# An eight-core recurrent block with cross-attention: two channel-mix products in three fp32r terms, the ones of the query rows by a DMA, another order of products beside the scan

## Chip, cores and metric

One Trainium2 chip, 8 cores, one program on all of them. The metric is the device time of the slowest core in microseconds (us). Each core has five engines with a queue each: TensorE (PE; its weight loads are shown as PEld), VectorE (DVE), ScalarE (ACT), GpSimd (POOL) and SyncE (SP). Engines wait for each other only by semaphores, and each works its own queue strictly in order. SP and ACT also issue DMAs.

## The reference, cut to what matters

Two layers over x (4, 512, 512) with a context (4, 1024, 512). The first is a recurrent block (token mixing with a data-dependent decay w) and then a channel mix:

```python
x5 = xn[:, :, None] + sx[:, :, None] * (maa_stack + xxx)        # five mixes of a token with the one before
w = exp(-exp(time_decay + tanh(x5[:, :, 1] @ decay_w1) @ decay_w2))
r, k, v = x5[:, :, 3] @ Wr.T, x5[:, :, 0] @ Wk.T, x5[:, :, 2] @ Wv.T;  g = silu(x5[:, :, 4] @ Wg.T)
def step(s, rkvw):                                              # 32 heads, a state of 16 x 16 each
    a = k_t[:, :, :, None] * v_t[:, :, None, :]
    out = einsum('bhk,bhkd->bhd', r_t, u * a + s)
    return (a + w_t[:, :, :, None] * s, out)
...
x = x + att * g @ Wo.T
xn2 = _ln(x, ln2_w, ln2_b);  sx2 = _token_shift(xn2, state[:, i0])
xk = xn2 + sx2 * ffn_maa_k;  xr = xn2 + sx2 * ffn_maa_r
rr = sigmoid(xr @ ffn_Wr.T)                                      # "receptance"
kk = square(relu(xk @ ffn_Wk.T))
x = x + rr * (kk @ ffn_Wv.T)                                     # "value"
```

The second is attention of 16 heads of 32 over the layer-normed context, with its output added behind a tanh gate:

```python
Q = hidden @ Wq.T;  K = a @ Wk.T;  V = a @ Wv.T;  attn = softmax(Q K^T * scale)
return hidden + tanh(gate) * ((attn @ V) @ Wo.T)
```

## The kernel before

Two cores share a batch element; each does 256 of its 512 tokens (OWN is 257, with the token ahead) and the state in front of them. Activations lie with channels on the 128 partitions in ET = 4 tiles, so a 512 x 512 product is 16 multiplications of a 128 x 128 weight tile with 256 or 257 columns. There is no scheduler: every queue is written out by hand, engine by engine, and its order is the program's.

**The scan** (NU = 32 steps u, two state columns each). DVE forms kv and scans it (`kv_pair`, `scan_pair`); POOL multiplies the state with r into a ring of six buffers rs; PE sums two steps at a time (`sum_pairs`). The products that don't depend on the scan are spread over its steps: `TASKS` lists them in PE's order, a few lines of arithmetic deal their pieces out to the steps, and task n writes PSUM bank 4 + n % 3, so it waits until the task three places ahead has been read. "decay", "later" and "total" make the decay products of the tokens ahead of the core's own, "values" and "keys" their v and k, "bonus" the u term, "gate" g, "rows" the attention's values, four at a time. ACT reads the results in the same order, with further work behind some tasks (`BEHIND`): the layer norm's last step on a context tile ("context"), and roundings to fp32r ("context high", "value weight", "key weight"). POOL subtracts the rounded from the whole ("low") at the step that `LOW_AT` gives.

**Three terms.** The attention's key and value products are already done so: a weight W and an input x are each split into high (rounded to fp32r) and low (the rest), and high x high + low x high + high x low are summed in PSUM (`three_parts`, L1405 to L1407). All other products are fp32, of which the profile shows two MATMUL records for one multiplication.

**Behind the scan** follow, each waiting for the one before: the heads' norm, product Wo, the second layer norm, the channel mix and the attention. PE fills the waits with the 32 chunks of the key product (`key_fill`; a chunk is three multiplications of 512 columns); `K_FILL` says how many are done by each of seven places. The channel mix on PE is fWk (L1297, one input tile after the other, so it begins when the first tile of xk is there), fWr and fWv (both L1286, one output tile after the other). ACT takes relu and, for rr, tanh; DVE the square and the sum into x3. PE then multiplies x3 with Wq (L1626), and begins the scores (L1648).

**Rows for the scores.** k_rows and q_rows are the operands of the scores: 96 rows hold high, high and low parts of 32 channels of a head, row 96 holds ones against a mask row, row 97 the row maxima against -1. POOL sets rows 96 and 97 of q_rows to one by a MEMSET (L667) when fWr is done, and counts rows_set. SP copies the keys into k_rows for one group of four heads after the other, 12 DMAs of 128 KB and one of the mask row each (L541, L544).

Of the kernel before, what the change touches and what calls it, by code (L numbers as in the profile page):

```python
# [85 lines left out]
def shape_constants():  # L86
# [9 lines left out]
    for n in range(ND):  # L96
        for h in range(HT):
# [28 lines left out]
TASKS = [("bonus", 0), ("decay", 0), ("values", 0), ("decay", 1), ("later", 0), ("total", 0), ("bonus", 1),  # L126
         ("later", 1), ("bonus", 2), ("bonus", 3), ("values", 1), ("keys", 0), ("keys", 1), ("gate", 0), ("gate", 1),
         ("gate", 2), ("state", 0), ("gate", 3), ("rows", 0), ("rows", 1), ("rows", 2), ("rows", 3), ("rows", 4),
         ("rows", 5), ("rows", 6), ("rows", 7), ("carried", 0), ("carried", 1)]
# [28 lines left out]
LOW_AT = {("context", 0): 12, ("context", 1): 13, ("context", 2): 15, ("context", 3): 15, ("context", 4): 16,  # L158
          ("context", 5): 18, ("context", 6): 19, ("context", 7): 20, ("value weight", 0): 4, ("value weight", 1): 6,
          ("value weight", 2): 7, ("value weight", 3): 8, ("key weight", 0): 25, ("key weight", 1): 26,  # L160
          ("key weight", 2): 27, ("key weight", 3): 27, ("receptance", 0): 22}
KEYS_READ_AT, STATE_READ_AT = (12, 13), 17
BONUS_OUT_AT = (9, 10, 11, 13)
# [4 lines left out]
BEHIND = {("values", 0): [("value weight", 0), ("value weight", 1)],  # L168
          ("decay", 1): [("value weight", 2), ("value weight", 3)], ("total", 0): [("context", 4)],
          ("later", 1): [("context", 5), ("context", 6)], ("values", 1): [("context", 7)],  # L170
# [27 lines left out]

PAIRED, AHEAD = 2, 2
# [4 lines left out]
K_FILL = [2, 5, 7, 10, 13, 16, 24]  # L204
# [16 lines left out]
def layer(nc, ctx, a, out_dram):  # L221
# [46 lines left out]
    W_high = {n: at(f"high_{n}", pS + SLOT * s, [P, ET, E], F32R) for n, s in (("Wv2", 5), ("Wk2", 3))}  # L268
    W_low = {n: at(f"low_{n}", pS + SLOT * s, [P, ET, E], F32R) for n, s in (("Wv2", 0), ("Wk2", 2))}
# [54 lines left out]
    rr = at("rr", pH, [P, ET, Q])  # L324
    x3 = at("x3", pV + 1032 * 5, [P, ET, Q])
# [10 lines left out]
    maskf = at("maskf", places["maa1"], [1, S2], F32R)  # L336
    mask8 = at("mask8", places["maa2g"], [1, S2], U8)
# [11 lines left out]
    Q_ONES = G  # L349
# [40 lines left out]
    xk_ready, xr_ready = sem("xk_ready"), sem("xr_ready")  # L390
# [6 lines left out]
    mask_made, rows_set = sem("mask_made"), sem("rows_set")  # L397
# [3 lines left out]
    late_added = sem("late_added")  # L401
    pv_done, added, summed, sum_inverted = sem("pv_done"), sem("added"), sem("summed"), sem("sum_inverted")
# [60 lines left out]
    def _(sp):  # L463
# [49 lines left out]
        sp.wait_ge(lr_gate_filled, 1)  # L513
        load(mask8[:], a["mask"], x_own_loaded)
# [7 lines left out]
        load_weight("fWr")  # L522
        for i in (12, 13, 14, 15):
            spread_chunk(i)
# [9 lines left out]
        def place_keys(g):  # L534


            sp.wait_ge(rows_set, g + 1 + (g == G - 1))
# [38 lines left out]
    def _(pool):  # L576
# [65 lines left out]
        pool.wait_ge(k_masked, 1)  # L642
# [44 lines left out]
    def _(act):  # L687
# [1147 lines left out]
```

## Time and profile before

| | |
|---|---|
| median of 3 runs | 269.92 us (269.84 to 270.2) |
| the profiled execution, its own time | 269.73 us |
| its span, core 5 (all cores: 265.9 to 267.9) | 267.9 us |
| busy PE / PEld / DVE / ACT / POOL | 244.3 / 168.3 / 205.1 / 115.2 / 130.4 us |
| granted TensorE clock, mean of the core | 0.999 |

The span is the time from the first to the last instruction of the slowest core; 1.8 us of the execution's time lie around it. Matmuls are pipelined, so a MATMUL row's duration overlaps the next one's; the spacing of starts tells what one costs. In the timelines a row may hold several instructions (x8), its duration then running from the first start to the last end.

### The profile page before, as it was taken

To read this page: it belongs to the slowest core of one execution; us is meant where nothing else is said; L and a number is where in the kernel's file an instruction comes from. 1 tells how busy PE (TensorE), PEld (TensorE's weight loads), DVE (VectorE), ACT (ScalarE), POOL (GpSimd) and SP (SyncE) were. 2 spreads that over 40 slices of the span, in tenths; PEclk is the share of its full clock that TensorE was granted. 3 is DMA by queue.
4 is the path that set the end of the run, shared out by engine and by line. 5 is a ranking of instruction groups with operands and counts; after the bars stand their busy time and mean duration, and the time that the engine had idled before them with its cause. 6 is when DMAs were issued, how large, how long until landed. Compare 5 with 4: busy or idle time off the path is not lost.

```text
span 267.9 us, 4071 instructions; the slowest of 8 cores (265.9 to 267.9 us)
## 1 busy us (share of the span) xinstructions
PE 244.3 (91%) x1478; PEld 168.3 (63%) x1478; DVE 205.1 (77%) x356; ACT 115.2 (43%) x211; POOL 130.4 (49%) x96
## 2 busy tenths in 40 slices
PE   0698998999999999999999899997988999998995
PEld 0554657885534777676568688884745555665663
DVE  2597897899799999898563786049889786879873
ACT  2377404595640812413350453107416455557540
POOL 1000541068797999999654000310017979688000
PEclk9999999999999999999999999999999999999999
DMA  6999996299998484200840786684036600000002
GB/s 129 260 300 330 301 292 189 79 265 333 245 273 214 108 246 130 78 2 0 313 157 2 191 204 137 143 199 158 0 79 139 141 2 0 3 0 2 2 2 78
DMA packets 17380, 38.35 MB, mean 143 GB/s; under 512 B 2782, under 2 KB 4735, under 8 KB 16976
## 3 DMA queue, kind: packets, MB, share of 16 engines
q1 hardware_dynamic: 16768, 36.51, 49.5%
q10 hardware_dynamic: 592, 1.59, 1.9%
q8 instruction: 12, 0.20, 0.3%
q14 instruction: 8, 0.07, 0.1%
HBM read 29.87 MB, written 1.06 MB: 115 GB/s over the span
## 4 chain that ended last, share of the span: by engine, by line
PE 72%; DVE 10%; DMA 4%; issue 3%; SPq 3%; ACT 2%; POOL 2%; POOLq 1%; ACTq 1%; DVEq 0%
PE bank L1286 16%; PE bank L1405 6%; PE bank L1648 5%; PE bank L1297 5%; PE bank L1406 5%; PE bank L1407 5%; DMA ctok<-in_ctok 4%; PE bank L1671 3%; PE bank L1418 3%; PE bank L1691 3%; SPq L465 3%; DVE mx L1206 3%; PE bank L1493 3%; PE bank L1714 3%; PE bank L1482 3%
## 5 line engine op out<-in xcount | busy, mean ns | idle before, releaser
L1206 DVE TENSOR_REDUCE mx<-bank 128x1 f32<-128x512 f32 x64 | 41.8, 685 | 8.5 <-PE bank L1648 7.7
L933 ACT ACTIVATE pt<-bank 128x1024 f32<-128x1024 f32 x32 | 31.5, 1024 | 25.0 <-PE bank L1671 24.2
L1054 DVE TENSOR_TENSOR_SCAN st<-bank,kv 128x256 f32<-128x256 f32 x64 | 40.3, 673 | 2.0 <-POOL rs L653 2.0
L653 POOL TENSOR_TENSOR rs<-st,r_sb 128x514 f32<-128x514 f32 x32 | 37.9, 1193 | 3.5 <-DVE st L1054 1.8
L1648 PE MATMUL bank<-k_rows,q_rows 97*128 97x512 f32 x64 | 26.6, 446 | 6.1 <-DVE mx L1206 3.4
L684 POOL TENSOR_TENSOR acc<-acc,pt 128x1024 f32<-128x1024 f32 x12 | 29.0, 2416 | 2.3 <-ACT pt L933 1.5
L1044 DVE TENSOR_TENSOR kv<-vb,bank 128x512 f32<-128x512 f32 x32 | 21.7, 682 | 3.4 <-DMA vb<-v_rows 1.3
L1648 PEld LDWEIGHTS bank<-k_rows,q_rows 97*128 97x128 f32 x64 | 11.5, 187 | 17.3 <-issue 8.9
L1671 PE MATMUL bank<-q_rows,k_rows 98*128 98x256 f32 x128 | 18.8, 288 | 1.2 <-ACT pt L933 0.8
L1671 PEld LDWEIGHTS bank<-q_rows,k_rows 98*128 98x128 f32 x128 | 17.3, 190 | 2.9 <-ACT pt L933 1.4
L589 POOL TENSOR_TENSOR mix_value<-mix_value,xn 128x512 f32<-128x512 f32 x3 | 3.5, 1150 | 30.1 <-DVE mix_recept L993 30.1
L1691 PE MATMUL bank<-pt,vals 128*32 128x256 f32 x256 | 17.1, 385 | 0.0
L667 POOL MEMSET q_rows<- 2x4096 f32 x1 | 3.5, 3508 | 27.9 <-PE bank L1286 27.9
L670 POOL MEMSET k_rows<- 2x4096 f32 x1 | 3.5, 3510 | 24.5 <-PE bank L1407 24.5
L851 ACT ACTIVATE k_part<-bank 128x512 fp32r<-128x512 f32 x8 | 4.7, 598 | 23.7 <-PE bank L1407 20.1
L1405 PE MATMUL bank<-c_high,high_Wk 128*128 128x512 f32 x32 | 14.3, 446 | 0.0
L1405 PE MATMUL bank<-high_Wv,c_high 128*128 128x512 f32 x32 | 13.4, 420 | 0.0
L820 ACT ACTIVATE vals<-bank 128x512 f32<-128x512 f32 x8 | 4.8, 598 | 20.1 <-PE bank L1407 20.1
L1407 PE MATMUL bank<-c_high,low_Wk 128*128 128x512 f32 x32 | 12.5, 392 | 0.0
L1406 PE MATMUL bank<-c_low,high_Wk 128*128 128x512 f32 x32 | 12.5, 392 | 0.0
L1406 PE MATMUL bank<-low_Wv,c_high 128*128 128x512 f32 x32 | 12.5, 391 | 0.0
L1407 PE MATMUL bank<-high_Wv,c_low 128*128 128x512 f32 x32 | 12.5, 390 | 0.0
(216 smaller groups left out, 544.3 us busy)
## 6 DMA issues: line engine op xcount, KB each, us to landing
vb<-v_rows SPq DMA_DIRECT2D x16, 512.0 KB, 9.3
k_rows<-k_part SPq DMA_DIRECT2D x48, 128.0 KB
ctok<-in_ctok SPq DMA_DIRECT2D x2, 1024.0 KB, 10.4
w_Wv<-in_Wv SPq DMA_DIRECT2D x2, 1024.0 KB, 14.6
w_Wk<-in_Wk SPq DMA_DIRECT2D x2, 1024.0 KB, 16.2
c<-in_cT SPq DMA_DIRECT2D x2, 1024.0 KB, 17.0
w_Wo<-in_Wo SPq DMA_DIRECT2D x2, 1024.0 KB, 6.5
w_Wr<-in_Wr SPq DMA_DIRECT2D x1, 1024.0 KB, 18.8
```

Of the source, the lines that this page charges most:

```text
L653: pool.tensor_tensor(rs[:, u % NRS], st[:, u % 2], r_sb[:, u // NPAIR, :].unsqueeze(1).to_broadcast([P, PAIR, OWN]), ALU.mult).then_inc(rs ...
L684: pool.tensor_tensor(acc[g % 2][:], before[:], pt[step % NPT][:], ALU.add).then_inc(added, 1)
L933: act.activation(pt[step % NPT][:].rearrange("p (e j) q -> p e (j q)", e=2), bank[:, e:e + 2, :], ACT.Exp, scale=SCALE).then_inc(exp_done, 1)
L1054: ins = dve.tensor_tensor_scan(st[:, u % 2, i, 1:OWN], bank[:, WPS + m // 2, m % 2 * KV:(m % 2 + 1) * KV], kv[:, u % 2, i, :], 0.0, ALU.mu ...
L1206: dve.reduce_max(mx[:, g % 2, i % HALF, n:n + 1], bank[:, tile % 2, :], AX.X).then_inc(scores_read, 1)
L1286: ins = pe.matmul(to, lhsT, rhs, start=(n == 0), stop=(n == len(pairs) - 1))
L1405: pe.matmul(to, high, moving_high, start=start, stop=False)
L1406: pe.matmul(to, high, moving_low, start=False, stop=False)
L1407: return pe.matmul(to, low, moving_high, start=False, stop=stop)
L1648: pe.matmul(bank[:, tile % 2, :], q_rows[0:MASK_ROW + 1, g, j, qt * P:(qt + 1) * P], k_rows[g][0:MASK_ROW + 1, j, h * L:(h + 1) * L], star ...
L1671: ins = pe.matmul(bank[:, EXP + 2 * (step % 2) + j // 2, j % 2 * Q:(j % 2 + 1) * Q], k_rows[g][:, j, kt * P:(kt + 1) * P], q_rows[:, g, j, ...
L1691: ins = pe.matmul(bank[D1 * j:D1 * (j + 1), att_bank(g), 0:Q], vals[:, kt, g * P + D1 * j:g * P + D1 * (j + 1)], pt[step % NPT][:, j, :], ...
```

## The change

1. **Order beside the scan.** In `TASKS` both decay products and both "later" products stand ahead of the value products, with "bonus" 1 and 2 between them; eight multiplications of the identity that stood ahead of the first "later" product are dropped. `BEHIND` and `LOW_AT` move the roundings along: the first two tiles of Wv2 are now rounded behind decay 1 and later 0, and three of the four "key weight" lows now come at step 28 (before: 26, 27, 27).
2. **fWr and fWv in three terms.** ACT makes the high parts and DVE the low parts, of weight and input: 16 instructions on each that were not there. The weight's parts for fWr are made early, ahead of the first key chunk's reading on ACT and behind the gating on DVE; all others in the channel mix.
3. **K_FILL** is [2, 5, 7, 11, 14, 18, 24] for [2, 5, 7, 10, 13, 16, 24].
4. **The ones of q_rows.** POOL's MEMSET goes. ACT issues a DMA from the tile `ones` to rows 96 and 97, after fWv (the rows' memory now holds split weights until then). PE's first scores wait for it.
5. Some semaphores are merged, and the load of the mask comes behind that of fWr.

```diff
-TASKS = [("bonus", 0), ("decay", 0), ("values", 0), ("decay", 1), ("later", 0), ("total", 0), ("bonus", 1),
-         ("later", 1), ("bonus", 2), ("bonus", 3), ("values", 1), ("keys", 0), ("keys", 1), ("gate", 0), ("gate", 1),
+TASKS = [("bonus", 0), ("decay", 0), ("decay", 1), ("later", 0), ("bonus", 1), ("later", 1), ("bonus", 2),
+         ("total", 0), ("values", 0), ("values", 1), ("keys", 0), ("keys", 1), ("gate", 0), ("gate", 1),
...
-BEHIND = {("values", 0): [("value weight", 0), ("value weight", 1)],
-          ("decay", 1): [("value weight", 2), ("value weight", 3)], ("total", 0): [("context", 4)],
+BEHIND = {("decay", 1): [("value weight", 0)], ("later", 0): [("value weight", 1)],
+          ("later", 1): [("context", 4), ("context", 5)], ("total", 0): [("context", 6)],
...
-        pool.wait_ge(fr_filled, ET // 2)
-        pool.memset(q_rows[MASK_ROW:NR].bitcast(F32), 1.0).then_inc(rows_set, 1)
...
+        for t in range(ET):
+            ffn_weight_high("fWr", t)
         act.wait_ge(st_ready, NU)
...
+        key_parts(1, 1)
         act.preload_act_table(ACT.Tanh)
-        key_parts(1, 1)
+        act.wait_ge(xkr_ready, 2 * ET)
+        for t in range(ET):
+            ffn_input_high("fWr", t, xr)
...
+        ffn_weight_high("fWv", 0)
+        for t in range(ET):
+            act.wait_ge(kk_ready, t + 1)
+            ffn_input_high("fWv", t, kk)
+            if t < ET - 1:
+                ffn_weight_high("fWv", t + 1)
...
+        act.wait_ge(fv_filled, ET)
+        act.dma_start(q_rows[MASK_ROW:NR].bitcast(F32).rearrange("r g j (n p) -> r (g j n) p", p=P),
+                      ones[0:NR - MASK_ROW, :].unsqueeze(1).to_broadcast([NR - MASK_ROW, G * GH * QT, P])).then_inc(q_ones_set, 16)
...
+        for t in range(ET):
+            ffn_weight_low("fWv", t)
+            ffn_input_low("fWv", t, kk)
...
-            if (n, t) == (0, 0):
-                keep_multiplying(8)
...
+            if m == 0:
+                pe.wait_ge(f_low_made, FFN.index(n) * ET + t + 1)
+                pe.wait_ge(x_low_made, FFN.index(n) * ET + t + 1)
+            return three_parts(to, tile_of(W_high[n], t, m), tile_of(W_low[n], t, m), x_high[n][:, t, :], x_low[n][:, t, :],
+                               t == 0, t == ET - 1)
```

PE's queue from the first decay product to the "total" products (w_dec_63 with dec is a decay product, mix_value a value product, pre_e with con or ones a "later" product, vec with pre_e a total, rs a sum), before:

```order
L1286 MATMUL bank<-w_dec_63,dec 128x512
L1474 MATMUL bank<-w_Wv,mix_value 128x512 x4
L1286 MATMUL bank<-w_dec_63,dec 127x512
L1343 MATMUL bank<-ident 128x128 x8
L1467 MATMUL bank<-pre_e,con 128x512
L1467 MATMUL bank<-pre_e,ones 128x512
L1286 MATMUL bank<-vec,pre_e 128x1 x8
```

and now, with what each waits for:

```order
L1335 MATMUL bank<-w_dec_63,dec 128x512 [waits r_read]
L1335 MATMUL bank<-w_dec_63,dec 127x512 [waits r_read]
L1514 MATMUL bank<-pre_e,con 128x512 [waits pe_ready,bonus_read]
L1514 MATMUL bank<-pre_e,ones 128x512
L1335 MATMUL bank<-bonus_sb,con 128x257 [waits bonus_in,pe_ready]
L1514 MATMUL bank<-pre_e,con 127x512 [waits pe_ready]
L1335 MATMUL bank<-bonus_sb,con 128x257 [waits bonus_in,pd_ready]
L1335 MATMUL bank<-vec,pre_e 128x1 [waits pe_ready,bonus_read]
L1335 MATMUL bank<-vec,pre_e 128x1 x7
L1521 MATMUL bank<-w_Wv,mix_value 128x512 [waits pd_ready]
```

The value product and the eight identities no longer stand between the decay products and the "later" product that needs them.

ACT's queue at the same place (high_Wv is a rounded tile of Wv2, pre_e the exponential of a decay product, pre_k that of a "later" product, att a bonus), before:

```order
L806 ACTIVATE pre_v<-bank,vec 128x512
L756 ACTIVATE high_Wv_76<-w_Wv_64 128x512 x2
L797 ACTIVATE pre_e<-bank 127x512
L756 ACTIVATE high_Wv_76<-w_Wv_64 128x512 x2
L801 ACTIVATE pre_k<-bank 128x512
```

and now:

```order
L805 ACTIVATE pre_e<-bank 127x512
L764 ACTIVATE high_Wv_76<-w_Wv_64 128x512
L809 ACTIVATE pre_k<-bank 128x512
L764 ACTIVATE high_Wv_76<-w_Wv_64 128x512
L824 ACTIVATE att<-bank 128x257
L809 ACTIVATE pre_k<-bank 127x512
```

A rounding of Wv2, which needs that weight's load, now stands ahead of the read of each of the first two "later" and bonus results.

ACT's queue from the second layer norm's table load to the first query part, now (before it held, of these, k_part_148 twice, kk, rr and q_part):

```order
L900 ACT_TABLE_LOAD
L871 ACTIVATE xr_high<-xr 128x256 x4
L859 ACTIVATE k_part_148<-bank 128x512 x2
L908 ACTIVATE kk<-bank 128x256 x4
L867 ACTIVATE high_fWv<-w_fWv 128x512
L871 ACTIVATE kk_high<-kk 128x256
L867 ACTIVATE high_fWv<-w_fWv 128x512
L917 ACTIVATE rr<-bank 128x512 x2
L933 DMA q_rows<-ones 2x32x128
L922 ACTIVATE q_part<-bank 128x256
```

## Rows read from the trace of the kernel before

**Rows 1.** The page's part 4, the chain that ended last: shares by engine.
```profile
PE 72%; DVE 10%; DMA 4%; issue 3%; SPq 3%; ACT 2%; POOL 2%; POOLq 1%; ACTq 1%; DVEq 0%
```

**Rows 2.** Timeline of PE, scan's start: start us, us, engine line op out<-in xcount.
```profile
60.82 3.60 PE L1474 MATMUL bank<-w_Wv,mix_value 128*128 128x512 f32 x8
...
65.11 1.95 PE L1343 MATMUL bank<-ident 128*128 128x128 f32 x16
66.90 1.02 PE L1467 MATMUL bank<-pre_e,con 128*128 128x512 f32 x2
```

**Rows 3.** Timeline of ACT, scan's start.
```profile
61.02 0.60 ACT L797 ACTIVATE pre_e<-bank 128x512 f32<-128x512 f32 x1
64.45 0.69 ACT L806 ACTIVATE pre_v<-bank,vec 128x512 f32<-128x512 f32 x1 [2.84 <-PE bank L1474]
65.04 1.14 ACT L756 ACTIVATE high_Wv<-w_Wv 128x512 fp32r<-128x512 f32 x2
```

**Rows 4.** Load of Wv2: SP's timeline; w_Wv's two loads to landing.
```profile
51.06 0.94 SPq L465 DMA_DIRECT2D w_Wv<-in_Wv  x1
...
DMA to landing us min/median/max: 13.9/14.6/15.2
```

**Rows 5.** Timelines of POOL and PE at the scan's end.
```profile
120.72 2.54 POOL L620 TENSOR_TENSOR low_Wk<-w_Wk,high_Wk 128x512 fp32r<-128x512 f32 x2
125.87 2.35 POOL L653 TENSOR_TENSOR rs<-st,r_sb 128x514 f32<-128x514 f32 x2 [0.30 <-DVE st L1054]
129.95 0.64 PE L1418 MATMUL bank<-rs,con 128*32 128x257 f32 x8
```

**Rows 6.** Timelines of PE and DVE from product Wo to xk; idle in brackets.
```profile
139.08 7.18 PE L1297 MATMUL bank<-att,w_Wo 128*128 128x257 f32 x32 [0.48 <-DVE att L1137]
151.67 0.70 PE L1286 MATMUL bank<-sum,mean_w 128*128 128x257 f32 x2 [0.85 <-DVE sum L1143]
156.68 0.48 DVE L1170 SCALAR_TENSOR_TENSOR xk<-sx,vec,xn 128x256 f32<-128x256 f32 x1
```

**Rows 7.** Timeline of PE, channel mix to first scores.
```profile
157.68 7.07 PE L1297 MATMUL bank<-xk,w_fWk 128*128 128x256 f32 x32
164.58 7.07 PE L1286 MATMUL bank<-xr,w_fWr 128*128 128x256 f32 x32
171.49 7.07 PE L1286 MATMUL bank<-kk,w_fWv 128*128 128x256 f32 x32
178.39 3.63 PE L1626 MATMUL bank<-x,w_Wq 128*128 128x256 f32 x16
181.89 0.70 PE L1648 MATMUL bank<-k_rows,q_rows 97*128 97x512 f32 x2
```

**Rows 8.** One fp32r multiplication of 256 columns: chain; the page's weight-load group.
```profile
201.99 0.95 PE bank L1671 x8
...
L1671 PEld LDWEIGHTS bank<-q_rows,k_rows 98*128 98x128 f32 x128 | 17.3, 190 | 2.9 <-ACT pt L933 1.4
```

**Rows 9.** Timeline of DVE, channel mix.
```profile
159.64 1.67 DVE L1173 SCALAR_TENSOR_TENSOR xr<-sx,vec,xn 128x256 f32<-128x256 f32 x4
162.07 1.29 DVE L1118 TENSOR_TENSOR k_part<-bank,k_part 128x512 fp32r<-128x512 f32 x2 [0.16 <-ACT k_part L851]
163.96 1.66 DVE L1180 TENSOR_TENSOR kk<-kk 128x256 f32<-128x256 f32 x4 [0.60 <-ACT kk L887]
```

**Rows 10.** DMAs with few or small pieces: SP, ACT; the page's part 6.
```profile
156.33 0.73 SPq L544 DMA_DIRECT2D k_rows<-maskf  x1
161.44 1.09 ACT L851 ACTIVATE k_part<-bank 128x512 fp32r<-128x512 f32 x2 [3.62 <-DMA k_rows<-maskf]
...
q_rows<-q_part SPq DMA_DIRECT2D x12, 64.0 KB, 2.0
c_rows<-c_stats ACTq DMA_DIRECT2D x1, 8.0 KB, 7.8
```

**Rows 11.** Engines' busy us, PEclk, DMA share, GB/s of one stretch.
```profile
176.00:180.00 4.00, 4.00 (x20) 3.42 (x19) 1.78 (x5) 0.00 (x0) 0.00 (x0) 1.00 0.95 212
```

More of the change, by code:

```diff
@@ L193 @@
 N_PLACED = 16 * (3 * GH + 1)
+FFN = ["fWr", "fWv"]
+SPLIT_ORDER = ["Wv2", "Wk2"] + FFN
 PAIRED, AHEAD = 2, 2
@@ L202 @@
 N_KEYS = G * HALF
-K_FILL = [2, 5, 7, 10, 13, 16, 24]
+K_FILL = [2, 5, 7, 11, 14, 18, 24]
 N_LAID = 2
@@ L267, in layer @@
     W = {n: at(f"w_{n}", pS + SLOT * s, [P, ET, E]) for s, names in enumerate(SLOTS) for n in names}
-    W_high = {n: at(f"high_{n}", pS + SLOT * s, [P, ET, E], F32R) for n, s in (("Wv2", 5), ("Wk2", 3))}
-    W_low = {n: at(f"low_{n}", pS + SLOT * s, [P, ET, E], F32R) for n, s in (("Wv2", 0), ("Wk2", 2))}
+    W_high = {n: at(f"high_{n}", pS + SLOT * s, [P, ET, E], F32R) for n, s in (("Wv2", 5), ("Wk2", 3), ("fWv", 0))}
+    W_high["fWr"] = at("high_fWr", places["maa1"], [P, ET, E], F32R)
+    W_low = {n: at(f"low_{n}", pS + SLOT * s, [P, ET, E], F32R) for n, s in
+             (("Wv2", 0), ("Wk2", 2), ("fWr", 1), ("fWv", 5))}
     c = at("c", places["c"], [P, ET, S2])
@@ L324, in layer @@
     rr = at("rr", pH, [P, ET, Q])
+    x_high = {"fWr": at("xr_high", pM + 10256, [P, ET, Q], F32R),
+              "fWv": at("kk_high", pV + 1032 * 4, [P, ET, Q], F32R)}
+    x_low = {"fWr": at("xr_low", pM + 1032, [P, ET, Q], F32R),
+             "fWv": at("kk_low", pM, [P, ET, Q], F32R)}
     x3 = at("x3", pV + 1032 * 5, [P, ET, Q])
@@ L512, in _ @@
         load(x2[:], a["xT"], x_own_loaded)
-        sp.wait_ge(lr_gate_filled, 1)
-        load(mask8[:], a["mask"], x_own_loaded)
+        sp.wait_ge(low_filled, ET + 1)
         for i in (6, 7):
@@ L522, in _ @@
         load_weight("fWr")
+        load(mask8[:], a["mask"], x_own_loaded)
         for i in (12, 13, 14, 15):
@@ L730, in _ @@
         act.wait_ge(c_summed, N_ASIDE)
-        act.activation(c_back[:], c_stats[:, first:KT, 0], ACT.Copy, scale=-E ** -0.5).then_inc(c_centred, 1)
-        act.wait_ge(c_centred, 1)
+        act.activation(c_back[:], c_stats[:, first:KT, 0], ACT.Copy, scale=-E ** -0.5).then_inc(c_summed, 1)
+        act.wait_ge(c_summed, N_ASIDE + 1)
         act.preload_act_table_set(LOG_EXP)
@@ L1010, in _ @@
         for t in range(ET):
[L1011 removed]
+            dve.wait_ge(low_filled, ET + 1)
             mix_of(GATE, t, t, gate_mix_read)
@@ L1180, in _ @@
             dve.tensor_tensor(kk[:, m, :], kk[:, m, :], kk[:, m, :], ALU.mult).then_inc(kk_ready, 1)
+        for t in range(ET):
+            ffn_weight_low("fWv", t)
+            ffn_input_low("fWv", t, kk)
         for m in range(ET):
@@ L1611, in _ @@
         for m in range(ET):
-            ins = rows(bank[:, 4 + m // 2, m % 2 * Q:(m % 2 + 1) * Q], [(tile_of(W["fWr"], t, m), xr[:, t, :]) for t in range(ET)])
+            for t in range(ET):
+                ins = ffn_product(bank[:, 4 + m // 2, m % 2 * Q:(m % 2 + 1) * Q], "fWr", t, m)
             if m % 2 == 1:
                 ins.then_inc(fr_filled, 1)
-        pe.wait_ge(*weight_loaded("fWv"))
-        pe.wait_ge(kk_ready, ET)
         for m in range(ET):
-            rows(bank[:, m, 0:Q], [(tile_of(W["fWv"], t, m), kk[:, t, :]) for t in range(ET)]).then_inc(fv_filled, 1)
+            for t in range(ET):
+                ins = ffn_product(bank[:, m, 0:Q], "fWv", t, m)
+            ins.then_inc(fv_filled, 1)
         def query_product(g, t):
```

91 lines of the change are left out of this document (52 added, 39 removed).

## The prediction, made before the changed kernel ran

> **What bounds the kernel now.** I read first the chain that ended last, by engine [rows 1]: 72% of it is PE, so what counts is when PE's queue moves on, and another engine only where PE waits for it. Then I read the timelines around the three places that the change touches. At the scan's start PE runs without a gap from the value product into the eight identities and the "later" products [rows 2]. At the scan's end POOL's last state product finishes at 125.87 + 2.35 = 128.2, and PE, which has key chunks to do, sums it only at 129.95 [rows 5]: PE sets the end, and POOL has 1.7 us in hand. In the channel mix PE's three products start 6.9 us apart with no idle time in the rows, and the first scores begin 3.5 us after product Wq does [rows 7]. DVE's and ACT's idle time there is not on the path.
>
> **Part 1, two products in three terms.** Each fp32 product now takes 171.49 - 164.58 = 6.91 us and 178.39 - 171.49 = 6.90 us [rows 7], 0.43 us for each of 16 multiplications. After, each has 48 fp32r multiplications of 256 columns. The trace has this form in the second scores: eight in 0.95 us, 0.119 us each [rows 8] (98 rows of the array are in use there, not 128; I take the price over, and bound it below by 256 columns at 2.4 GHz, 0.107). So 48 x 0.119 = 5.7 us, 1.2 us less for each product, 2.4 us in all; by the lower bound 1.8 each, 3.5 in all. From above, a multiplication of 128 rows could cost more than one of 98; I see no reason in the rows, and 10% more would take back 1.1 us.
>
> The Trainium skill has a rule against this: "TensorE: Matmul & The Clock Gate", section "The mechanism", says that a weight load overlaps a running multiplication only when it goes to another row group. By it each multiplication would bear its load, which the profile gives as 190 ns [rows 8], and a product would take 48 x (0.107 + 0.19) = 14.3 us. The trace doesn't agree: the row of 0.119 us has a load ahead of each multiplication, all in the same rows.
>
> What must be ready for it: the parts. For fWr, xr is complete at 159.64 + 1.67 = 161.3 [rows 9]. ACT rounds four tiles of 256 columns (at most the 0.57 us each of a 512 column tile [rows 3], and I take 0.3 to 0.4), DVE subtracts them at 1.66 / 4 = 0.42 us [rows 9], behind one key part of 0.6 us. So the parts are there at about 163.6. Behind them stand ACT's and DVE's two parts of key group 2, of which fWr's bank needs the first: 0.6 us more on DVE, 164.3, against fWk's end at about 164.4. So the cover, fWk, is used up nearly to the end: I put 0.1 us of wait here. If xr's split took ACT the full 0.57 us each, it would be 0.7 us.
>
> For fWv: relu is done near 165.2, the squares (four in 1.66 us [rows 9]) near 166.4. DVE then has four pairs of a 512 column (0.65, half of the 1.29 for two [rows 9]) and a 256 column subtraction (0.42): 4.3 us, done at 170.7. ACT's pairs (0.57 + 0.4) run from 165.2 and end at 169.1, ahead of DVE. fWr on PE ends at 164.5 + 5.7 = 170.2, and fWv wants its fourth input tile only after nine multiplications, at 171.3. The cover holds with 0.5 us to spare, so no wait; with multiplications at 0.107 us the need comes at 170.6, and 0.1 us of the extra gain is lost. ffn_weight for fWr costs nothing: ACT idles before the first key part, and DVE's four subtractions (2.6 us) behind the gating end ahead of Wo's first output (Wo runs 7.18 us [rows 6]). Without that cover they would cost their 2.6 us.
>
> **Part 2, K_FILL.** One more chunk (3 x 0.23 = 0.69 us) stands ahead of Wo, where PE idled 0.48 us [rows 6]: Wo is 0.2 us later. Another fills the 0.85 us of idle time ahead of the variance [rows 6], at no cost. Two fewer stand ahead of fWk: xk's first tile is ready at 156.68 + 0.48 = 157.16 [rows 6], with Wo's 0.2 at about 157.4, and PE will idle for it and start at 157.5 against 157.68 [rows 7]. Net gain 0.2 us.
>
> **Part 3, the order beside the scan.** The eight identities are 66.90 - 65.11 = 1.8 us of PE's time [rows 2]. All other pieces are the same, so PE is 1.8 us ahead, less what it now waits. The first wait is for the second exponential: the decay products now end at 60.82 + 0.86 = 61.7 (two records of 0.43 us each; the value product's eight take 3.6 us with the last one's tail [rows 2]); ACT, done with pre_e 0 at 61.62 [rows 3], needs to 62.35: 0.7 us of idle time. "later" 0 ends at 64.1. The next wait is not seen in the diff: ACT's queue now has the rounding of Wv2's first tile ahead of the read of "later" 0. Wv2's load is issued at 51.06 and takes at least 13.9 us to land [rows 4], so 64.96, and before it was first used at 65.04 [rows 3]. So ACT stands still from 62.35 to 65.0, rounds (0.57), reads "later" 0 until 66.2, rounds again, and reads bonus 1 until 67.1. On PE, bonus 2 waits for the first of these reads (0.7 us idle) and "total" for the second (0.45 us). The idle time is 0.7 + 0.7 + 0.45 = 1.85 us against 1.8 us removed: nothing is left. I take 0.0.
>
> POOL's lows of Wv2 wait for the same roundings, which delays the scan's fifth step by up to 0.8 us; DVE is ahead of PE by 3 us at the scan's end, so I count nothing for it. At the scan's end three lows of Wk2 (1.27 us each, 2.54 for two [rows 5]) now stand together behind step 28, so POOL's last product ends near 129.0 instead of 128.2: under PE's 129.95, 0.9 us in hand. So even a PE that gained its 1.8 us would give back all beyond 0.9 here. Bounds of part 3: a gain of 0.9 us, a loss of 0.5 us if a read falls one place later.
>
> **Part 4, the ones.** The MEMSET was done well ahead of need. Now ACT issues a DMA when fWv is done, and PE's first scores wait. From fWv's end (171.49 + 7.07 = 178.56) to the first scores at 181.89 [rows 7] lie 3.3 us, which stay. Beyond that the DMA is on the path, and so is all behind it: DVE runs without a gap from the first maximum on. How long it takes no row shows: 2 rows in 64 pieces of 512 bytes. From below 2.0 us, a 64 KB copy into the same tile in a quiet stretch; from above 7.8 us, ACT's own store of 8 KB in small pieces while loads fill the engines; the nearest is the mask row's copy, 16 KB, 161.44 - 156.33 = 5.1 us, in the same traffic of key copies but last in its queue [rows 10]. That traffic stays where it is (SP is bound by its own 0.6 us per issue), with a DMA share of 0.95 around 178 [rows 11]. I take 4.5 us, between the last two bounds of this kind but nearer to the 5.1: 0.1 + 4.5 - 3.3 = 1.3 us of wait. The ends are no wait and 4.6 us.
>
> The Trainium skill's "DMA: Bandwidth & Descriptors", section "Queues, rings and completion order", says that a DMA's semaphore increment is ordered behind every earlier write of its DMA engine, across queues. By it the ones would count as landed only after key copies in front of them, which speaks for the busy row and against the quiet one.
>
> **Sum.** Scan 0.0; K_FILL -0.2; wait ahead of fWr +0.1; fWr and fWv -2.4; the ones +1.3: -1.2 us. Against the profiled execution's own 269.73 us this is 268.5; the median of the runs lies 0.2 above it, so 268.7.
>
> **The rivals.** (a) *The ones land in time*: the quiet row holds, the wait is 0, and the time is 267.4. For it: 32 KB is little. Against: the DMA share of 0.95. (b) *The ones land late*: with the 7.8 us of ACT's small store, 4.6 us of wait, 269.9 - 2.5 + 4.6 = 272.0. It decides the sign from a landing of 3.3 + 2.5 = 5.8 us on, 0.7 above the mask row's; this is the case on the other side. (c) *The scan also gains*, because Wv2 lands earlier or ACT reads sooner: 0.9 us by POOL's limit, 267.8 with the ones as forecast. Against: the landing is read from a row. (d) *The scan loses*: a later read costs 0.5 us, 269.2. (e) *The gain is eaten by waits for the parts*: ACT's rounding at 0.57 us a tile and DVE's pairs at 1.3 us make up to 1.5 us, and with the ones nothing is left: 270.2, no change. Against: the durations above. (f) *The loads don't overlap*: two products of 14.3 us, 15 us slower, 285; by the trace hardly possible.
>
> **How the numbers follow.** The forecast (wait for the ones of 0.5 to 2.2 us) 0.45; (a) 0.22; (b) 0.12; (c) 0.06; (d) 0.06; (e) 0.08; (f) 0.01. About 0.2%, 0.5 us, is what a measurement of this kernel can tell from no change. Faster by more: the forecast all but its upper end (0.38), (a), (c), half of (d): 0.70. Within: 0.07 of the forecast, half of (d), (e)'s middle: 0.14. Slower: (b), part of (e), (f): 0.16. The range goes from 266.6, (a) with multiplications at 0.107 us, to 270.8, which takes in (e) and the first third of (b).
>
> **What would show it.** Right: in the new trace the fWr and fWv products start 5.7 us apart; ACT idles from about 62.4 to 65.0 and PE has about 1.8 us of idle time between 61 and 68; the key product's first chunks and the last sum are where they were, at 129.9; PE idles 1 us ahead of fWk; PE waits 1.3 us for the ones at about 179.4. Wrong: more than 0.3 us of idle time ahead of fWr or fWv, a last sum away from 129.9 by more than 0.5, or a landing far from 4.5 us, which moves the time one for one.

## The result, and the profile after

The changed kernel takes 268.81 us (median of 20 runs, 266.6 to 301.2) against 269.83 (269.1 to 270.6) beside it: ratio 0.994, interval 0.992 to 0.9959. By this ratio it is faster, by 0.4 to 0.8%. The forecast of 268.7 is nearly met, but by a sum of errors. In some executions cores of a die ran at a granted clock of about 0.81 over most of the time (on two chips in 44 of 83 executions of kernels with the new products, and in 4 of 61 of the others); the ratios and the table below leave these out, and the ratios also what took over 1.5% longer than the quickest of its kernel. Six executions of the changed kernel, of 270.8 to 275.1 us, are left out in this way (three of code_16 and one of ident_back below), each with a core whose clock fell for a while. With them, 19 executions, the median is 268.6 (0.995 of before's) and the mean 269.5 (0.999), and neither is clear of the scatter. So the gain is shown for executions without the deepest falls, and these take most of it back.

The new runs scatter over 8 us, those of before over 1.5. The cores of the profiled execution show why. View: span and mean granted clock of each core.

```profile
core 0: 266.2 us, clock 1.000
core 1: 262.4 us, clock 1.000
core 2: 267.5 us, clock 0.987
core 3: 264.0 us, clock 1.000
core 4: 263.2 us, clock 1.000
core 5: 264.9 us, clock 1.000
core 6: 270.1 us, clock 0.979
core 7: 264.7 us, clock 1.000
```

A core that keeps 2.4 GHz is 2 to 3 us shorter than before's (core 5: 264.9 for 267.9); two cores that fell to 1.2 GHz for a while are 3 to 6 us longer than these, and the slowest core is the metric. So two things are to be explained, the 3 us of a core that keeps its clock, and the falls. I compare core 5 of both, clock 1.000 now.

Timeline of PE and of ACT after, scan's start (answers to [rows 2, 3]; start us, us, engine line op, idle before and what ended it):

```profile
59.75 1.88 PE L1335 MATMUL bank<-w_dec,dec 65*128 65x512 f32 x4
62.41 1.10 PE L1514 MATMUL bank<-pre_e,con 128*128 128x512 f32 x2 [0.78 <-ACT pre_e L805]
63.35 1.02 PE L1514 MATMUL bank<-pre_e,ones 127*128 127x512 f32 x2
64.21 0.60 PE L1335 MATMUL bank<-bonus_sb,con 128*128 128x257 f32 x2
64.64 1.02 PE L1514 MATMUL bank<-pre_e,con 127*127 127x512 f32 x2
65.50 0.60 PE L1335 MATMUL bank<-bonus_sb,con 128*128 128x257 f32 x2
```
```profile
61.67 0.60 ACT L805 ACTIVATE pre_e<-bank 127x512 f32<-127x512 f32 x1 [0.26 <-PE bank L1335]
64.07 0.63 ACT L764 ACTIVATE high_Wv<-w_Wv 128x512 fp32r<-128x512 f32 x1 [1.80 <-DMA w_Wv<-in_Wv]
64.61 0.58 ACT L809 ACTIVATE pre_k<-bank 128x512 f32<-128x512 f32 x1
```

The wait for the second exponential is there (0.78 us). The two further waits of the forecast are not: Wv2 landed at 64.07, and on the other cores at 60.8 to 64.7 or before ACT asked for it. The end of the scan, POOL and then PE (answers to [rows 5]):

```profile
120.80 3.76 POOL L630 TENSOR_TENSOR low_Wk<-w_Wk,high_Wk 128x512 fp32r<-128x512 f32 x3
124.52 2.35 POOL L663 TENSOR_TENSOR rs<-st,r_sb 128x514 f32<-128x514 f32 x2
127.16 1.20 POOL L663 TENSOR_TENSOR rs<-st,r_sb 128x514 f32<-128x514 f32 x1 [0.28 <-DVE st L1084]
```
```profile
128.89 0.64 PE L1467 MATMUL bank<-rs,con 128*32 128x257 f32 x8
```

POOL ends at 128.36, hardly later than before's 128.2 (129.0 was forecast), and the last sum comes 1.1 us sooner, not at the same place. From Wo to the first scores (answers to [rows 6, 7]):

```profile
138.08 7.11 PE L1346 MATMUL bank<-att,w_Wo 128*128 128x257 f32 x32
156.59 7.14 PE L1346 MATMUL bank<-xk,w_fWk 128*128 128x256 f32 x32 [0.84 <-DVE xk L1214]
...
163.39 0.47 PE L1454 MATMUL bank<-xr_high,high_fWr 128*128 128x256 f32 x1
163.69 0.28 PE L1455 MATMUL bank<-xr_low,high_fWr 128*128 128x256 f32 x1
163.81 0.28 PE L1456 MATMUL bank<-xr_high,low_fWr 128*128 128x256 f32 x1
...
169.27 0.28 PE L1454 MATMUL bank<-kk_high,high_fWv 128*128 128x256 f32 x1
...
174.93 0.81 PE L1680 MATMUL bank<-x,w_Wq 128*128 128x256 f32 x3
...
179.12 0.69 PE L1702 MATMUL bank<-k_rows,q_rows 97*128 97x512 f32 x2 [0.56 <-DVE q_rows L1246]
```
```profile
175.12 1.29 ACTq L933 DMA_DIRECT2D q_rows<-ones  x1
```

The rows are 0.119 us apart, and the two products take 5.88 and 5.66 us. The first scores name DVE as releaser, which had written its first part at 177.7 already; what came last is the ones' DMA, about 3.9 us behind its issue.

Four stretches by the spacing of starts, before and after, median of the cores that keep their clock: scan, from product Wr to the first head mean, 78.4 and 77.8 us (core 5 78.29 and 77.43, the shortest 78.25 and 77.24). Head mean to fWk 27.15 and 27.14. fWk to Wq 20.72 and 18.34. Wq to first scores 3.47 and 4.13.

Now a fall. Core 6 after, windows of 2 us: busy us of PE, PEld, DVE, ACT, POOL, then PEclk, DMA share, GB/s:

```profile
196.00:198.00 2.00, 1.87 (x10) 0.93 (x8) 1.47 (x4) 0.00 (x0) 0.44 (x1) 1.00 0.47 105
198.00:200.00 2.00, 1.41 (x3) 0.53 (x3) 2.00 (x4) 0.60 (x1) 2.00 (x1) 1.00 0.22 47
200.00:202.00 2.00, 1.51 (x8) 1.51 (x9) 0.99 (x2) 0.44 (x1) 1.07 (x1) 0.69 0.48 109
202.00:204.00 2.00, 1.55 (x5) 0.79 (x4) 1.16 (x2) 1.50 (x2) 0.36 (x1) 0.50 0.82 178
```

PE's next row after the thin stretch, the first second scores, and the part of the DMA view of 197.2 to 197.6 us that counts packets by queue:

```profile
200.49 1.88 PE L1725 MATMUL bank<-q_rows,k_rows 98*128 98x256 f32 x8 [0.68 <-DMA q_rows<-mt]
```
```profile
q8 instruction: 1, 0.02, 23.2%
q1 hardware_dynamic: 29, 0.02, 15.8%
```

The maxima's DMA (mt) landed 3.2 us behind its issue at 197.29, and 3.8 on core 2; on the other six, PE went on 2.4 us behind it without a wait. On both a 16 KB packet of the instruction queue q8 was moving just then, on the others it came 4.1 to 5.9 us behind the issue, and before 7.5 us or more. So one kind of fall has a late DMA ahead of it. The experiments found a second, commoner one.

### The profile page after: what moved, and what is told of

It is laid out like the page before. It is cut to its first block, busy times and chain, and to the rows that moved or that the text cites. A ratio compares the mean times of both kernels' runs of the same rounds, so it can differ in the third digit from the quotient of the medians.

```text
span 270.1 us, 4141 instructions; the slowest of 8 cores (262.4 to 270.1 us)
## 1 busy us (share of the span) xinstructions
PE 244.4 (90%) x1494; PEld 167.8 (62%) x1494; DVE 212.0 (78%) x372; ACT 121.3 (45%) x227; POOL 126.9 (47%) x95
## 4 chain that ended last, share of the span: by engine, by line
PE 62%; DMA 12%; DVE 11%; SPq 4%; ACT 3%; issue 3%; POOL 2%; POOLq 1%; ACTq 1%; DVEq 0%
PE bank L1454 6%; PE bank L1456 6%; PE bank L1455 6%; PE bank L1702 5%; PE bank L1346 5%; DMA ctok<-in_ctok 5%; DMA w_Wv<-in_Wv 5%; PE bank L1725 4%; PE bank L1745 4%; PE bank L1467 3%; PE bank L1335 3%; DVE mx L1255 3%; PE bank L1540 3%; PE bank L1768 3%; PE bank L1521 3%
## 5 line engine op out<-in xcount | busy, mean ns | idle before, releaser
L1702 PE MATMUL bank<-k_rows,q_rows 97*128 97x512 f32 x64 | 27.8, 476 | 6.4 <-DVE mx L1255 4.2
L1702 PEld LDWEIGHTS bank<-k_rows,q_rows 97*128 97x128 f32 x64 | 12.1, 203 | 17.9 <-issue 9.8
L1725 PE MATMUL bank<-q_rows,k_rows 98*128 98x256 f32 x128 | 20.6, 306 | 1.9 <-DMA q_rows<-mt 1.0
L1725 PEld LDWEIGHTS bank<-q_rows,k_rows 98*128 98x128 f32 x128 | 19.0, 208 | 4.1 <-DMA q_rows<-mt 1.8
L1745 PE MATMUL bank<-pt,vals 128*32 128x256 f32 x256 | 18.0, 400 | 0.0
L1398 PE MATMUL bank<-ident,xtok 128*128 128x128 f32 x16 | 3.7, 424 | 9.0 <-DMA ident<-in_ident 9.0
```

The lines of the kernel that those rows point to most:

```text
L1702: pe.matmul(bank[:, tile % 2, :], q_rows[0:MASK_ROW + 1, g, j, qt * P:(qt + 1) * P], k_rows[g][0:MASK_ROW + 1, j, h * L:(h + 1) * L], star ...
L1725: ins = pe.matmul(bank[:, EXP + 2 * (step % 2) + j // 2, j % 2 * Q:(j % 2 + 1) * Q], k_rows[g][:, j, kt * P:(kt + 1) * P], q_rows[:, g, j, ...
L1745: ins = pe.matmul(bank[D1 * j:D1 * (j + 1), att_bank(g), 0:Q], vals[:, kt, g * P + D1 * j:g * P + D1 * (j + 1)], pt[step % NPT][:, j, :], ...
```

## The experiments

For each kernel: ratio to before with its interval; the median span of cores whose mean clock was 0.998 or more ("keeping"); and the core executions with a mean clock of 0.9955 or less ("fallen"). Each kernel has its own before beside it, on the same chip: changed_again, ident_back, cover_8 and ones_memset the first of the three sets of before, scan_only, mix_only, code_16 and code_32 the second, no_identities, highs_behind and fwv_only the third.

| kernel | ratio | keeping | fallen |
|---|---|---|---|
| before, three sets of runs | 1 | 267.0, 267.5, 267.6 | 2, 13, 2 of 248, 232, 160 |
| changed, first runs | 0.994 (0.992 to 0.9959) | 264.0 | 33 of 152 |
| changed_again | 0.9954 (0.9915 to 0.9993) | 263.9 | 16 of 72 |
| scan_only | 1.0057 (1.0024 to 1.0089) | 266.3 | 23 of 88 |
| no_identities | 1.0104 (1.0073 to 1.0136) | 267.1 | 22 of 48 |
| mix_only | 0.9943 (0.9905 to 0.998) | 265.3 | 7 of 96 |
| ident_back | 0.991 (0.987 to 0.995) | 264.7 | 2 of 48 |
| highs_behind | 0.9926 (0.9893 to 0.9958) | 264.5 | 2 of 40 |
| code_16 | 0.9974 (0.9946 to 1.0001) | 265.0 | 24 of 104 |
| code_32 | 1.0281 (1.0224 to 1.0338) | 267.1 (4 cores) | 28 of 32 |
| cover_8 | 1.0007 (0.9967 to 1.0047) | 264.8 | 14 of 56 |
| ones_memset | 0.996 (0.991 to 1.0011) | 263.7 | 6 of 32 |
| fwv_only | 1.0017 (0.9994 to 1.0041) | 264.8 | 13 of 56 |

**scan_only**: `TASKS`, `LOW_AT`, `BEHIND`, `BONUS_OUT_AT` of the changed kernel in the kernel before, and

```diff
-            if (n, t) == (0, 0):
-                keep_multiplying(8)
```

> The kernel before with the new order of the scan and its times for the low parts alone; the 8 identities ahead of the first product of the later rows are gone; the channel mix is the old one. Theory of the code packet (the granted clock falls on a core when a 16 KB packet of the instruction queue q8 lies beside the DMA of the first maxima, which then lands 0.7 to 1.2 us late): against before, TensorE's program is shorter by 16 multiplications and 16 weight loads, so that packet moves away from the maxima's DMA (before it came 6 to 8 us behind it), no core falls to 1.2 GHz in the attention, the runs lie as close together as those of before, and the time is before minus the scan's gain on the slowest core, 0.3 to 0.9 us: 268.9 to 269.5. Theory of the thin stretch (the clock falls because the new kernel's TensorE is thinner behind its channel mix, ones' wait included): also no fall, so this run doesn't part the two. Rival for the scan: its gain of 0.6 is a difference between two single executions, and the time is within 0.2 per cent of before.

A keeping core is 1.2 us shorter than before's beside it, yet the kernel is slower by 0.2 to 0.9%, and 26 of 100 cores fall. I had expected no falls: the code packet is far from the maxima's DMA here. So the packet is not what makes most of them. Where they happen no trace of this kernel shows: its one fallen core in the profile fell at 30 us, ahead of the scan and behind 2.51 us of idle time for DVE.

**mix_only** is the other half: the same four tables back to before's and the identities in, channel mix and ones as changed.

> The changed kernel with the scan's old order, its old times for the low parts and the 8 identities; the channel mix in three terms and the ones by the DMA stay. A core at 2.4 GHz throughout should need 0.3 to 0.9 us more than the changed kernel's 262.4 to 265 (263 to 266). Theory of the code packet: TensorE's program ahead of the attention is longer by 16 multiplications and 16 weight loads than the changed kernel's, so the packet comes some 2 us sooner, 1 to 3 us behind the issue of the maxima's DMA on most cores: it meets that DMA on as many cores as before or more, and the median is 269.5 or above, runs spread over 3 us and more. Theory of the thin stretch: the channel mix and the ones are the same, so as many cores fall as in the changed kernel (one to four of eight), median 269.2 to 269.7.

A keeping core gains 2.2 us and the falls are 7 of 100: the new channel mix, with the ones and K_FILL, by itself brings about the changed kernel's ratio (on another chip). Two cores of its profile fell. Core 3 fell at 182 us, behind ones that landed 4.3 us after their issue; core 5 fell at 69 us, with the identities in place, where ACT waited 2.84 us for Wv2 and PE then 2.70 us for ACT. Its packet stood within 3.3 us of the maxima's issue on all cores of the profile and no maxima came late: to be near is not enough. What decides there stays open.

**code_16** and **code_32** put N = 16 or 32 small multiplications ahead of fWk:

```diff
+        for _ in range(N):
+            pe.matmul(bank[:, 0, 0:8], tile_of(W_high["Wk2"], 0, 0), c_high[:, 0, 0:8], start=True, stop=True)
         pe.wait_ge(*weight_loaded("fWk"))
```

> The changed kernel with 16 extra multiplications of 8 moving columns ahead of the channel mix's first product, where TensorE idles 0.8 us for DVE; their result is overwritten. By themselves they cost 0 to 0.5 us. Theory of the code packet: the program ahead of the attention is 32 instructions longer, the q8 packet comes some 2 us sooner against the maxima's DMA (4 us behind its issue on most cores now), so more cores are caught: more than the one to four of eight, median 270 or above. Theory of the thin stretch: nothing near the scores changes; as many cores as now, median 268.8 to 269.2.

> The same with 32 such multiplications: 64 instructions more. By themselves they cost 0 to 1 us. Theory of the code packet: the packet comes 4 to 6 us sooner than in the changed kernel, on most cores ahead of the maxima's DMA, so that it is past when that DMA is issued; few or no cores fall, and the median is 266.8 to 267.8 with runs within 1.5 us. Theory of the thin stretch: as many cores fall as now, median 268.8 to 269.8.

The theory of the packet failed in both, and of the rival only the share of falls with 16 came out. With 16 the packet moved to 3.3 us ahead of the maxima's issue up to beside it, no core fell there, and the share of falls stayed at 23 of 100. With 32 nearly all cores fell, most at places of their own making: the 32 took 3.5 us in which PE's array has little to do, the clock fell behind them, and the channel mix slipped until the ones' DMA was issued together with Wo2's 1 MB load. Core 0, PE, ACT's queue and SP's queue:

```profile
185.25 0.70 PE L1704 MATMUL bank<-k_rows,q_rows 97*128 97x512 f32 x2 [3.54 <-DMA q_rows<-ones]
```
```profile
178.28 1.28 ACTq L933 DMA_DIRECT2D q_rows<-ones  x1
```
```profile
178.28 0.38 SPq L475 DMA_DIRECT2D w_Wo<-in_Wo  x1
```

So the ones land 6.7 to 8.5 us behind their issue where that load starts within 0.2 us of it (six cores), 4.6 at 0.6 us, and 3.6 to 4.2 in the changed kernel, where it starts 3.2 to 4.6 us later. My rival of the late ones is real; this kernel stands some 2.6 us away from it.

**changed_again**, the changed kernel once more:

> The changed kernel once more, on the chip and beside the runs of the three below. In its first profile six cores stayed at 2.4 GHz with spans of 262 to 265 and two fell to 1.2 GHz at 200 us, behind a DMA of the first maxima that came 0.7 and 1.2 us late while a code packet of q8 was moving. Theory of the late maxima: again none to three cores of this profile fall there, each with a wait for the maxima's DMA ahead of the fall, and the ratio to before is 0.990 to 0.997. Rival: the falls of the first profile were an accident of that chip, and the ratio is below 0.990.

The ratio holds, but its one fallen core fell at another place, the scan's start. Core 0, ACT, PE and windows:

```profile
65.07 0.63 ACT L764 ACTIVATE high_Wv<-w_Wv 128x512 fp32r<-128x512 f32 x1 [4.03 <-DMA w_Wv<-in_Wv]
65.61 0.58 ACT L809 ACTIVATE pre_k<-bank 128x512 f32<-128x512 f32 x1
```
```profile
61.18 1.10 PE L1514 MATMUL bank<-pre_e,con 128*128 128x512 f32 x2 [0.78 <-ACT pre_e L805]
...
66.24 0.70 PE L1335 MATMUL bank<-bonus_sb,con 128*128 128x257 f32 x2 [1.80 <-ACT pre_k L809]
67.03 3.58 PE L1335 MATMUL bank<-vec,pre_e 128*128 128x1 f32 x16
```
```profile
64.00:66.00 2.00, 0.44 (x2) 0.00 (x0) 1.90 (x4) 0.93 (x2) 0.22 (x1) 1.00 1.06 392
66.00:68.00 2.00, 1.67 (x7) 1.26 (x7) 0.79 (x2) 2.00 (x5) 2.00 (x2) 0.74 1.07 329
68.00:70.00 2.00, 2.00 (x11) 2.00 (x11) 1.69 (x3) 1.15 (x3) 2.00 (x3) 0.50 1.03 262
```

Wv2 is late, ACT stands behind it, PE behind ACT, and then the clock goes to 1.2 GHz for 6.8 us in which the small products of "total" take 3.58 us instead of 1.9. This scan takes 82.99 us against 77.24 to 78.3 on its neighbours. It is the wait that I had named, on a core where the load is late; I had counted its time and not the clock behind it.

**no_identities**: the kernel before without `keep_multiplying(8)`, nothing else.

> The kernel before without its 8 identities in the scan, nothing else. Theory that the identities hold the clock (kernels without them had 22 to 26 of 100 core executions with a mean clock of 0.9955 or less, kernels with them 1 to 7): here too 15 or more of 100, each such core 2 to 5 us longer than its neighbours, and the median 0.5 to 2.5 us above before's though a core that keeps its clock is 0 to 1 us shorter. Rival, that the order is at fault and not the identities: as few low cores as in before, and the time is before's or up to 0.8 us less.

```profile
64.99 1.02 PE L1286 MATMUL bank<-w_dec,dec 65*127 65x512 f32 x2
67.55 1.25 PE L1465 MATMUL bank<-pre_e,con 128*128 128x512 f32 x2 [1.53 <-ACT pre_e L797]
68.60 1.91 PE L1465 MATMUL bank<-pre_e,ones 127*128 127x512 f32 x2
```

That is PE on core 1, span 273.2, whose clock falls at 68. The identities cost before nothing: without them PE idles 1.53 us there, and the shortest scans stay at 78.25 us. Taking them out makes 46 of 100 cores fall and the kernel 1.0% slower. They hold the clock.

**ident_back**: the changed kernel with

```diff
+            if (n, t) == (0, 0):
+                pe.wait_ge(r_read, 2 * ET)
+                keep_multiplying(8)
```

> The changed kernel with the 8 identities put back ahead of the first product of the later rows, in the new order of the scan, where TensorE now idles 0.8 us for ScalarE's second exponential. They take 1.8 us. My sum said that taking them out is worth 0 since the idle takes their place: then the scan of this kernel is as long as the changed kernel's plus 0.3 to 1.0 us (1.8 less 0.8 of idle, less what the following waits give back), and the ratio to before is 0.001 to 0.004 higher. Theory that the identities hold the clock up at the scan's start: fewer cores fall to 1.2 GHz at 62 to 74 us, and the median is the same or lower in spite of them.

Both theories were right in part. A keeping core loses 0.8 us (shortest scan 78.01), 4 of 100 fall instead of 22, and the ratio is 0.991, the best of all kernels, though its interval overlaps the changed kernel's. On one core ACT waited 2.61 us for Wv2 and the clock held.

**highs_behind**: in the changed kernel ACT's two high parts stand behind both pre_k copies, POOL's lows at steps 4 and 5.

```diff
-BEHIND = {("decay", 1): [("value weight", 0)], ("later", 0): [("value weight", 1)],
-          ("later", 1): [("context", 4), ("context", 5)], ...
+BEHIND = {("later", 1): [("value weight", 0), ("value weight", 1),
+          ("context", 4), ("context", 5)], ...
```

> The changed kernel with ScalarE's first two high parts of Wv2 behind both pre_k copies, where in the changed kernel they stand between the exponentials and those copies, and with GpSimd's first two low parts 2 steps and 1 step later. In seven profiles of the changed scan every core whose ScalarE waited 2.5 us or more there for Wv2's load had TensorE idle over 1 us for pre_k and in all but one fell to 1.2 GHz at 66 to 74 us. Theory that this wait makes most of the falls: low cores go from 22 of 100 to 10 or less, the median is 1 to 2 us below the changed kernel's (ratio to before 0.987 to 0.991), a core that keeps its clock stays at 263.5 to 264.5 us. Rival, that without the identities TensorE is too thin there anyway: 20 of 100 or more still fall and the ratio stays at 0.994 to 0.996.

2 of 40 fell (of fwv_only beside it, with the changed scan, 13 of 56), and on cores 0 to 3 of its profile ACT waited for Wv2 nowhere and the scan took 77.2 to 78.2 us. The share came out as expected, the ratio didn't reach 0.991, and its interval takes in the changed kernel's.

The traces of the eight kernels that have the changed scan and leave the high parts where it puts them bear the theory out, more finely than its expectation says. On nine of their 62 cores ACT waited 2.57 to 4.03 us for Wv2 and PE then 0.34 to 1.80 us for pre_k (over 1 us on five of them only): eight of the nine fell there, at 67 to 71 us. On seven ACT waited 2.03 to 2.49 us and PE 0.26 at most: three fell. On the other 46 ACT waited less, and none fell there.

**highs_memset**, highs_behind with the ones by memset, left one run of seven to compare (268.1 us): nothing follows from it.

> The kernel with the high parts behind pre_k and also the ones by GpSimd's memset. The memset had TensorE wait 0.26 us ahead of its first scores on all eight cores of its profile, the DMA 0.19 to 0.77. Expected against the same kernel with the DMA: 0 to 0.3 us less, and no core with a longer wait there; should be the fastest of all, ratio to before 0.985 to 0.990 if the wait for Wv2 makes the falls, 0.993 to 0.996 if it doesn't.

**cover_8**: 8 fp32r multiplications of 256 columns into the second scores' bank, ahead of the wait for the maxima.

> The changed kernel with 8 multiplications of 256 columns in one fp32r pass (0.119 us each, 0.95 in all; their result is overwritten) between the last score tile ahead of the second scores and the wait for the first maxima's DMA. Theory of the late maxima: no core falls to 1.2 GHz at 198 to 206 us any more; a core that never fell gets 0.5 to 1.0 us slower, so the runs lie closer together, the quickest up by 0.5 to 1.0 and the median 0.3 lower to 0.3 higher than the changed kernel's. Rival (the fall comes from the thin stretch in the first scores, 176 to 186 us, and only shows later): as many cores fall as before and all runs are 0.5 to 1.0 us longer.

No core of the profile fell at 200 us, and a keeping core is 0.9 us longer, as expected; but 25 of 100 fell, the three of the profile at the scan's start. It is a cover for the rarer place, and too dear.

**ones_memset**: the ones by `pool.memset` behind fv_filled instead of the DMA.

> The changed kernel with the ones of the query rows written by a GpSimd memset behind the last value product instead of ScalarE's DMA. The nearest row is the memset of 2x4096 at 3.51 us against the DMA's 3.5 to 4.0 us to landing (hidden for 3.4 of them by the query products and their copies). By my terms the first scores start 0 to 0.5 us sooner on a core (median 0.2), the ratio to before is 0.001 lower at most, which this measurement can't tell; a memset has no other transfer to wait for, so no core has a wait of over 1 us ahead of its first scores. Rival: the memset is slower beside VectorE than in the row, 4.5 us or more, and the first scores start 0.5 us later.

```profile
177.85 0.70 PE L1702 MATMUL bank<-k_rows,q_rows 97*128 97x512 f32 x2 [0.26 <-POOL q_rows L678]
```
```profile
174.25 3.51 POOL L678 MEMSET q_rows<- 2x4096 f32 x1 [32.44 <-PE bank L1456]
```

Wq to scores is 3.89 us on every core, against 3.8 to 4.4 with the DMA: 0.25 us less, and steady. One core (3) fell at 199.5 us behind late maxima (3.8 us) with a q8 packet 1.3 us behind their issue, the third such case; two more fell at the scan's start.

**fwv_only**: `FFN = ["fWv"]`, and fWr as before.

> The changed kernel with the receptance product left in full fp32 and only the value product in three fp32r terms; its parts, and ScalarE's and VectorE's work on them, are left out for the receptance. By the sum each product gives 6.9 - 5.7 = 1.2 us, so a core that keeps its clock is 1.2 us longer than in the changed kernel (265.2 against 264.0), and the stretch from the channel mix's first product to the query product goes from 18.34 to 19.5 us. Rival: VectorE's and ScalarE's work on the receptance's parts held the value product's parts up, and the stretch grows by less than 1.0. The scan is the changed one, so the share of low cores stays at 20 to 25 of 100 and the median is 0.996 to 1.000 of before's.

```profile
154.90 7.14 PE L1338 MATMUL bank<-xk,w_fWk 128*128 128x256 f32 x32 [0.84 <-DVE xk L1208]
161.88 7.07 PE L1327 MATMUL bank<-xr,w_fWr 128*128 128x256 f32 x32
```

fWk to Wq is 19.59 us, 1.25 more than with both, as expected; but head mean to fWk is 26.79 us against 27.14. So with fWr's parts 0.35 us are lost ahead of fWk, and fWr in three terms is worth 0.9 us, not 1.2. Core 5 of the changed kernel shows where, in the rows of DVE and ACT:

```profile
139.15 2.49 DVE L1178 TENSOR_TENSOR low_fWr<-w_fWr,high_fWr 128x512 fp32r<-128x512 f32 x4
144.00 0.79 DVE L1192 TENSOR_TENSOR x<-x,bank 128x257 f32<-128x257 f32 x2 [2.36 <-PE bank L1346]
...
149.94 0.96 DVE L1173 TENSOR_TENSOR sum<-sum,hsq 128x257 f32<-128x257 f32 x2 [0.46 <-ACT hsq L891]
```
```profile
148.19 1.41 ACT L891 ACTIVATE hsq<-xc 128x257 f32<-128x257 f32 x4 [1.68 <-DVE xc L1199]
```

It is not the time of the four subtractions, which end 2.36 us ahead of Wo's first output. It is a pause of DVE at the sum of squares, 0.46 us though ACT's last square is done at 149.60. The pause is 0.46 or 0.47 us on every core of every kernel with fWr's parts, and 0.10 us on every core of before, scan_only, no_identities and fwv_only. What makes it stays open.

A keeping core is 2.8 us shorter than before's beside it, the changed kernel's 3.1; the ratio, 1.0017, lies a little above the 0.996 to 1.000 expected.

## Why the prediction was nearly right, and where not

- **Products, -2.4.** Right: 20.72 to 18.34 us, -2.38. The load of each multiplication is hidden although both use all 128 rows of the array; the rule weighed in the prediction doesn't hold here either (it would give 28.6 us for the two products, which took 11.5). No wait for parts inside.
- **K_FILL -0.2, wait ahead of fWr +0.1.** The stretch to fWk did not change (27.15, 27.14). fwv_only parts it: the pause of DVE that comes with fWr's parts, which no term held, takes 0.35 (the parts' work ahead of Wo costs nothing, as I had put it), and what is left, a gain of 0.36, is K_FILL's if nothing else acts there. fWr starts 6.80 us behind fWk: no wait.
- **Ones, +1.3.** The mechanism was right, its size was off: +0.7 us, for a landing of 3.6 to 4.2 us instead of 4.5.
- **Scan order, 0.0.** Wrong. On a core that keeps its clock it gives 0.9 us (core 5) or 1.0 (the shortest scans; scan_only 1.2), which is 1.8 of identities less 0.78 of idle time; the bound of -0.9 was nearly right, but not for its reason. By the prediction's own sign, a last sum more than 0.5 away from 129.9, this part failed. The step that failed is "So ACT stands still from 62.35 to 65.0": I took the landing from SP's issue row and the shortest duration of w_Wv's loads, while it came at 64.07 on core 5, 0.9 us sooner than that, and up to 4 us sooner on others, so that the further idle time, put at 0.7 and 0.45 us, came only on some cores of later runs. And POOL's end was no limit: PE's last sum moved to 128.89 with POOL done at 128.36.
- **What no term held.** Identities removed and idle time in their place were equal in my sum. They are not equal for the clock. Falls lengthen a core by some 3 us (median 267.0 against 264.0 in the first runs), and with 22 of 100 falling 14 of 19 executions had one. The slowest core's median lies 2.7 us above a keeping core's, and 1.0 to 1.3 in the sets of before: the falls cost about 1.5 us.
- **The sum.** For core 5 -0.9 (scan), 0.0, -2.4, +0.7, and -0.2 each ahead of product Wr and in the attention: -3.0, its spans' difference (267.9, 264.9). With +1.5 of falls it is -1.5 us, where -1.2 was forecast and -1.2 measured over the same 19 executions (-1.0 by the medians of all, -1.6 by the ratio, which leaves six with deep falls out). A gain that I missed (0.9), a wait that I put too high (0.6) and a price that I had not seen (1.5) cancelled: that 268.7 was nearly met is luck.

Scan_only, no_identities and ident_back show that the missing identities bring the falls; mix_only, with the 2.38 us between fWk and Wq, shows that the two products carry the gain. That in the changed scan Wv2's late load starts the falls at the scan's start is shown by the waits on the 62 cores and by the share of falls in highs_behind; that curing it gains time is not shown. The Trainium skill, "TensorE: Matmul & The Clock Gate", section "HAM oscillation — how this bites in real kernels", describes a kernel whose TensorE waits for a DMA between bursts and drops to the lower clock each time. The trace agrees for the falls in the attention and for changed_again's, which have such a wait ahead, of 0.7 to 5.1 us; in three falls of cover_8 and fwv_only PE had waited 0.26 us at most behind its first 0.78, and in no_identities a wait of 1.53 us for ACT was enough on some cores and not on others.

## What to carry to other kernels

Multiplications that fill a wait may cost nothing and buy the clock: before taking them out, take out them alone and look at every core's clock, not only at the busy time. On eight cores the slowest one counts, so a fall on one core in five is paid in most executions, and medians of cores and of the metric are to be kept apart. A landing time is to be read from the wait that it ends, on all cores, since it differed by 4 us between them.

## What the runs showed of the hardware

- DMAs are held up by another queue's packet. With the 16 KB packet of q8 inside it, SP's train of 12 DMAs took 7.9 to 9.4 us instead of 7.7 or 7.8, and in three cases, with the packet 0.1 to 1.3 us behind the issue, a 4 KB DMA took 3.2 to 3.8 us instead of under 2.4. The Trainium skill's "DMA: Bandwidth & Descriptors", section "Queues, rings and completion order", has an engine go from queue to queue only after a whole packet; that agrees, but in four other cases (changed_again, mix_only, two cores of code_16) with the packet 0.2 to 1.0 us behind the issue, nothing was late.
- Where that packet falls goes with the length of PE's program. With before's number of MATMULs it came 7.5 to 8.3 us behind the maxima's issue (fwv_only 6.4 to 7.7 on the cores at full clock), with 16 fewer 7.5 to 11.5, with 16 more 0.1 to 5.9 behind it, with 32 more from 3.3 us ahead of it to 3.1 behind, and with 48 more (code_32) 0.7 to 7.6 ahead.
- An fp32r multiplication of 8 columns starts 0.109 us behind the one before (32 in 3.49 us), of 256 columns 0.119: narrow ones make poor filler.
